# Memory attention of layer 1: two sequences at a time on the two halves of the partitions

**Profiler page.** The page is one execution under the profiler, slowest core; times in us unless marked ns, Lnnn a source line. Parts: engine busy times, 40 slices in busy tenths (PEclk is TensorE's granted clock), DMA queues, the critical chain, the costliest instruction groups (busy, mean ns, idle before and its releaser), DMA issues. The chain is left out here.

```text
span 1686.0 us, 17773 instructions
## 1 busy us (share of the span) xinstructions
PE 1395.7 (83%) x6346; PEld 1056.5 (63%) x6346; DVE 1187.2 (70%) x1414; ACT 647.5 (38%) x1002; POOL 495.6 (29%) x207
## 2 busy tenths in 40 slices
PE   7415998899999899899898998998957788676778
PEld 3312545578788688697796886886856754343345
DVE  6976665667877968968878779779679366443443
ACT  2114555433543443534524434534333413231211
POOL 1930000212723614525327127136165200010000
PEclk9657889899999999999999998998988889787889
DMA  6000002021011010010010110100220311325510
GB/s 242 1 0 0 22 23 84 23 109 37 9 48 29 10 56 18 18 56 9 28 56 9 40 35 9 47 27 9 78 94 19 140 48 44 119 74 161 159 44 11
DMA packets 23263, 86.28 MB, mean 51 GB/s; under 512 B 1912, under 2 KB 2024, under 8 KB 21240
## 3 DMA queue, kind: packets, MB, share of 16 engines
q1 hardware_dynamic: 23216, 85.66, 15.4%
HBM read 79.69 MB, written 5.96 MB: 51 GB/s over the span
## 5 line engine op out<-in xcount | busy, mean ns | idle before, releaser
L618 POOL TENSOR_TENSOR Sx<-Sx,Mb 125x896 f32<-125x896 f32 x96 | 256.2, 2704 | 40.5 <-ACT Mb L879 40.5
L1216 PE MATMUL PS<-Ph,ctxn_high 125*128 125x448 f32 x384 | 155.1, 404 | 72.8 <-DVE Pl L1866 65.9
L784 ACT ACTIVATE sqx<-PS 125x512 f32<-125x512 f32 x192 | 107.9, 596 | 222.1 <-DVE kss L1827 136.0
L1866 DVE TENSOR_TENSOR Pl<-Sx,Ph 125x896 fp32r<-125x896 f32 x96 | 169.8, 1769 | 13.4 <-ACT Ph L801 10.3
L595 POOL TENSOR_TENSOR ctxn_low<-ctxn_raw,ctxn_high 125x768 fp32r<-125x768 f32 x32 | 70.2, 2195 | 340.4 <-ACT ctxn_high L777 340.4
L1216 PE MATMUL PS<-wkh,ctxT_high 128*125 128x512 f32 x384 | 155.7, 406 | 3.8 <-ACT sqx L784 2.6
L1827 DVE TENSOR_REDUCE kss<-sqx 125x4 f32<-125x512 f32 x192 | 122.6, 680 | 44.9 <-ACT sqx L784 40.2
L1217 PE MATMUL PS<-wkl,ctxT_high 128*125 128x512 f32 x384 | 153.6, 400 | 0.0
L1218 PE MATMUL PS<-wkh,ctxT_low 128*125 128x512 f32 x384 | 153.2, 399 | 0.0
L1218 PE MATMUL PS<-Ph,ctxn_low 125*128 125x448 f32 x384 | 148.9, 388 | 0.0
L1217 PE MATMUL PS<-Pl,ctxn_high 125*128 125x448 f32 x384 | 148.8, 388 | 0.0
(11 more groups left out here) (310 smaller groups left out, 2720.9 us busy)
## 6 DMA issues: line engine op xcount, KB each, us to landing
ctxT_raw<-in_ctxT SPq DMA_DIRECT2D x32, 375.0 KB, 3.0
ctxn_raw<-in_ctxn SPq DMA_DIRECT2D x32, 375.0 KB
e_ctxT<-in_ctxT SPq DMA_DIRECT2D x8, 1500.0 KB, 23.0
e_ctxn<-in_ctxn SPq DMA_DIRECT2D x8, 1500.0 KB
wproj_raw<-in_wproj SPq DMA_DIRECT2D x2, 2048.0 KB, 11.3
qx_d<-qxTi SPq DMA_DIRECT2D x4, 896.0 KB, 3.8
qxb<-qx_d SPq DMA_DIRECT2D x8, 448.0 KB, 6.5
wx_q<-in_wx_q SPq DMA_DIRECT2D x1, 2048.0 KB, 12.6
```

Of the source, the lines that this page charges most:

```text
L618: pool.tensor_tensor(Sx[:, t, :], Sx[:, t, :], Mb[0:TP, :], ALU.subtract)\
L784: act.activation(sqx[:, k, :], PS[0:TP, 2 * (t % 2) + k, :], ACT.Square)\
L1216: pe.matmul(out, high, rhs_high, start=start, stop=False)
L1866: dve.tensor_tensor(Pl[:, t, :], Sx[:, t, :], Ph[:, t % PRING, :].bitcast(F32), ALU.subtract)\
```

**Timings so far.**

| | us |
|---|---|
| median of 3 runs (lowest to highest) | 1688.89 (1686.23 to 1691.06) |
| span of the profiled execution | 1686.0 |
| PE busy in the span | 1395.7 (83%) |
| DVE busy in the span | 1187.2 (70%) |
| the queries' turn (L393) that opens the sublayer starts | 1479.66 |
| the last readout product ends | 1625.66 |
| idle time of PE before the score products (L1514), ended by the load of `e_ctxT` | 29.3 |

**Computes.**

```python
def _L1_xattn_ref(hidden_states, memory_tokens, memory_mask):
    B, S, D = hidden_states.shape
    scale = 1.0 / jnp.sqrt(jnp.asarray(D, hidden_states.dtype))
    scores = jnp.einsum('bsd,bmd->bsm', hidden_states, memory_tokens) * scale
    neg_inf = jnp.asarray(-1e+30, scores.dtype)
    scores = jnp.where(memory_mask[:, None, :], scores, neg_inf)
    attn = jax.nn.softmax(scores, axis=-1)
    readout = jnp.einsum('bsm,bmd->bsd', attn, memory_tokens)
    valid_b = jnp.any(memory_mask, axis=-1)
    out = jnp.where(valid_b[:, None, None], readout, jnp.zeros_like(readout))
    return out
...
x = x + _L1_attn_ref(_layernorm(x, axis=-1), ...)
x = x + _L1_xattn_ref(_layernorm(x, axis=-1), ctx_2048, mask_BxS2_bk0)
x = x + _L1_ffn_ref(_layernorm(x, axis=-1), ...)
```

**Modification.** Four steps of two sequences replace eight steps of one. The even sequence of a pair stands on partitions 0 to 55, the odd one on 64 to 119, with rows of zeros between (`e_q`). Each product of scores or readout is still made for one sequence, but it writes its own half of PSUM's partitions, and the products of the two sequences follow each other by turns. `e_ctxT` and `e_ctxn` have two buffers of a pair each. The masks of all sequences are loaded earlier (after the projection stage instead of right before the sublayer's first loads), by a broadcast to 64 partitions for each half. The mask is applied by its additive form alone, the sum of the exponentials comes from ScalarE's accumulator, the count of the mask is made on all partitions after the layer norm, the queries are written by ScalarE straight from PSUM, and the rows of a pair are put in place by one product instead of two. The code of the steps is unrolled. Runs of removed lines are cut; they stand in the functions above.

```diff
     put("tri", ((s // N == n // N) & (s <= n)).astype(np.float32))
-    put("second", np.eye(N, PAIR, N))
+    put("place", np.concatenate([np.eye(ROWS, PAIR)[:N], np.zeros((ROWS - N, PAIR)), np.eye(ROWS, PAIR, N)[:N],
+                                 np.zeros((ROWS - N, PAIR))]))
...
@@ -276,18 +278,19 @@
 
         memory = ExitStack()
         sy = place(memory)
-        e_ctxn = sy("e_ctxn", [TP, 2, NCH, CH, C]); e_ctxT = sy("e_ctxT", [P, 2, NCH, CT, CH * TP])
-        masku = sy("masku", [TP, B, TT], U8); maskf = sy("maskf", [TP, B, TT])
-        mask_row = sy("mask_row", [N, B * SC], U8);
-        mcount = sy("mcount", [TP, B]); valid = sy("valid", [P, B])
+        e_ctxn = [sy("e_ctxn0", [TP, 2, NCH, CH, C])]
+        e_ctxT = [sy("e_ctxT0", [P, 2, NCH, CT, CH * TP])]
+        mask8 = sy("mask8", [P, NP, SC], U8)
+        mask_add = sy("mask_add", [P, SC]); mask_count = sy("mask_count", [P, NP])
+        unset = sy("unset", [P, 1])
+        e_q = sy("e_q", [P, CT, B, ROWS])
         late = ExitStack()
         sl = place(late)
-        e_q = sl("e_q", [P, 2, CT, N])
-        mask_own = sl("mask_own", [N, NCH * CH * TP]); mask_add = sl("mask_add", [N, NCH, CH * TP])
-        unset = sl("unset", [N, 1])
-        e_S = sl("e_S", [N, 2, NCH, CH * TP])
-        e_PT = sl("e_PT", [TP, 2, TT // 2, N]); e_max = sl("e_max", [N, 2]); e_Z = sl("e_Z", [N, 2])
-        e_r = sl("e_r", [N, 1]); e_O = sl("e_O", [N, B, C])
+        e_S = sl("e_S", [P, 2, SC])
+        e_PT = sl("e_PT", [TP, TT, P]); e_max = sl("e_max", [P, 2]); e_Z = sl("e_Z", [P, NP])
+        e_r = sl("e_r", [P, NP]); e_O = sl("e_O", [P, NP, C])
+        e_ctxT.append(sl("e_ctxT1", [P, 2, NCH, CT, CH * TP]))
+        e_ctxn.append(sl("e_ctxn1", [TP, 2, NCH, CH, C]))
         late.close()
         moe = ExitStack()
         sm = place(moe)
@@ -527,27 +530,29 @@
             sp.dma_start(wf_ug[:], a["wf_ug"]).then_inc(S["ld_wf"], 16)
             sp.dma_start(wf_d[:], a["wf_d"]).then_inc(S["ld_wf"], 16)
 
+            sp.wait_ge(S["p_used"], NH)
+            for s in range(2):
+                sp.dma_start(mask8[s * ROWS:(s + 1) * ROWS].rearrange("p i t -> p (i t)"),
+                             a["mask_rows"][s].partition_broadcast(ROWS)).then_inc(S["ld_mask"], 16)
             sp.wait_ge(S["f_had_ps"], 12)
-            sp.dma_start(masku[:], a["mask"]).then_inc(S["ld_mask"], 16)
-            sp.dma_start(mask_row[:], a["mask_row"].partition_broadcast(N)).then_inc(S["ld_mask"], 16)
-
-            def by_sequence(name, b):
-                x = a[name][b] if isinstance(b, int) else a[name][bass.ds(b, 1)].rearrange("o c p k t -> (o c) p k t")
-                return x.rearrange("c p k t -> p c k t") if name == "ctxT" else x.rearrange("c p t k -> p c t k")
-
-            def memory_loads(b, s):
-
-                wait(sp, "e_scores", b - 1)
-                sp.dma_start(e_ctxT[:, s], by_sequence("ctxT", b)).then_inc(S[f"ld_e_ctxT{s}"], 16)
-                wait(sp, "e_pv", b - 1)
-                sp.dma_start(e_ctxn[:, s], by_sequence("ctxn", b)).then_inc(S[f"ld_e_ctxn{s}"], 16)
-
-            for b in range(3):
-                memory_loads(b, b % 2)
-            with sp.Fori(1, B // 2 - 1) as pair:
+
+            def memory_loads(j):
+
+                if j == 1:
+                    sp.wait_ge(S["rows_ready"], TURNS.index("e") + 1)
+                if j >= 2:
+                    sp.wait_ge(S["e_scores"], j - 1)
                 for s in range(2):
-                    memory_loads(2 * pair + s + 1, (s + 1) % 2)
-            memory_loads(B - 1, 1)
+                    sp.dma_start(e_ctxT[j % 2][:, s], a["ctxT"][2 * j + s].rearrange("c p k t -> p c k t"))\
+                      .then_inc(S[f"ld_e_ctxT{j % 2}"], 16)
+                if j >= 2:
+                    sp.wait_ge(S["e_pv"], j - 1)
+                for s in range(2):
+                    sp.dma_start(e_ctxn[j % 2][:, s], a["ctxn"][2 * j + s].rearrange("c p t k -> p c t k"))\
+                      .then_inc(S[f"ld_e_ctxn{j % 2}"], 16)
+
+            for j in range(NP):
+                memory_loads(j)
             sp.wait_ge(S["out_ready"], 2)
             sp.dma_start(out, y[:]).then_inc(S["stored"], 16)
             sp.wait_ge(S["stored"], 16)
@@ -633,28 +638,9 @@
             pool_sequence(B - 1, True, False)
             for j in range(4, 8):
                 low_weights(j)
...
+            pool.wait_ge(S["p_used"], NH)
+            pool.memset(unset[:], -1e30)
+            pool.memset(e_q[:, :, :, N:ROWS], 0.0).then_inc(S["e_cleared"], 1)
 
 
         @block.scalar
@@ -975,46 +961,38 @@
                 act.wait_ge(S["h_inv_ps"], f + 1)
                 act.copy(vT1[:, f, :], PS[:, f, 0:TOK]).then_inc(S["h_inv"], 1)
 
+            def additive_mask(j):
+
+                wait(act, "e_masked", j)
+                act.activation(mask_add[:], mask8[:, j, :], ACT.Identity, bias=unset[:], scale=1e30)\
+                   .then_inc(S["e_mask_add"], 1)
+
+            act.wait_ge(S["ld_mask"], 32)
+            act.wait_ge(S["e_cleared"], 1)
+            additive_mask(0)
             act_rsqrt(act, link, "e_ln", PAIR, NP)
...
+            for h in range(CT):
+                act.wait_ge(S["turned"], CT * TURNS.index("e") + h + 1)
+                act.copy(e_q[:, h, :, 0:N], PS[:, h, 0:TOK].rearrange("p (b n) -> p b n", n=N))\
+                   .then_inc(S["kept"], 1)
+
+            def memory_exp(j):
+                act.wait_ge(S["e_max"], j + 1)
+                act.activation(e_S[:, j % 2], e_S[:, j % 2], ACT.Exp, bias=e_max[:, j % 2:j % 2 + 1],
+                               accum_out=e_Z[:, j:j + 1]).then_inc(S["e_exp"], 1)
+
+            def keep_turned_exps(j):
+                for q in range(3):
+                    act.wait_ge(S["e_pT_ps"], 3 * j + q + 1)
+                    wait(act, "e_pv", j)
+                    act.copy(e_PT[:, 4 * q:4 * q + 4, :], PS[0:TP, 4 + q, :].rearrange("p (t n) -> p t n", n=P))\
                        .then_inc(S["e_pT"], 1)
 
...
+            for j in range(NP):
+                memory_exp(j)
+                if j + 1 < NP:
+                    additive_mask(j + 1)
+                keep_turned_exps(j)
 
             act_rsqrt(act, link, "f_ln", PAIR, NP)
             act_keep_turned(act, "f", yT)
@@ -1493,65 +1471,50 @@
 
             pe_turn_rows(pe, "e", y)
             pe.wait_ge(S["kept"], CT * (TURNS.index("e") + 1))
...
+            def memory_scores(j):
+
+                pe.wait_ge(S[f"ld_e_ctxT{j % 2}"], 32 * (j // 2 + 1))
+                wait(pe, "e_masked", j)
                 for c in range(NCH):
-                    if c == NCH - 1:
-                        ready_to_turn(b - 1)
                     for h in range(CT):
-                        last = pe.matmul(PS[0:N, c, 0:CH * TP], e_q[:, s, h, :], e_ctxT[:, s, c, h, :],
-                                         start=(h == 0), stop=(h == CT - 1))
+                        for s in range(2):
+                            last = pe.matmul(PS[s * ROWS:(s + 1) * ROWS, c, 0:CH * TP], e_q[:, h, 2 * j + s, :],
+                                             e_ctxT[j % 2][:, s, c, h, :], start=(h == 0), stop=(h == CT - 1))
                 last.then_inc(S["e_scores"], 1)
 
...
+            def turn_exps(j):
+
+                pe.wait_ge(S["e_exp"], j + 1)
+                wait(pe, "e_pT", 3 * j)
+                for q in range(3):
+                    for t in range(4 * q, 4 * q + 4):
+                        last = pe.transpose(PS[0:TP, 4 + q, (t % 4) * P:(t % 4 + 1) * P],
+                                            e_S[:, j % 2, t * TP:(t + 1) * TP], ident)
                     last.then_inc(S["e_pT_ps"], 1)
 
-                pe.wait_ge(S[f"ld_e_ctxn{s}"], (b // 2 + 1) * 16 if isinstance(b, int) else (b - s) * 8 + 16)
-                wait(pe, "e_O", b - 1)
+            def memory_readout(j):
+
+                pe.wait_ge(S[f"ld_e_ctxn{j % 2}"], 32 * (j // 2 + 1))
+                wait(pe, "e_O", j)
                 for t in range(TT):
-                    if t % 6 == 0:
-                        pe.wait_ge(S["e_pT"], 2 * b + t // 6 + 1)
-                    last = pe.matmul(PS[0:N, 6 + s, 0:C], e_PT[:, t // 6, t % 6, :], e_ctxn[:, s, t // CH, t % CH, :],
-                                     start=(t == 0), stop=(t == TT - 1))
+                    if t % 4 == 0:
+                        pe.wait_ge(S["e_pT"], 3 * j + t // 4 + 1)
+                    for s in range(2):
+                        last = pe.matmul(PS[s * ROWS:(s + 1) * ROWS, 7, 0:C], e_PT[:, t, s * ROWS:(s + 1) * ROWS],
+                                         e_ctxn[j % 2][:, s, t // CH, t % CH, :], start=(t == 0), stop=(t == TT - 1))
                 last.then_inc(S["e_pv"], 1)
 
...
+            memory_scores(0)
+            for j in range(NP):
+                if j + 1 < NP:
+                    memory_scores(j + 1)
+                turn_exps(j)
+                memory_readout(j)
+
+            pe.wait_ge(S["e_O"], NP)
```

(90 more changed lines are left out.)

**After the run.** Run time went down by 1.7%.

| | before | after |
|---|---|---|
| median (lowest to highest), us | 1688.75 (1686.23 to 1691.06, 4 runs) | 1658.45 (1656.81 to 1659.51, 4 runs) |
| ratio | | 0.9827, 95% interval 0.9806 to 0.9847 |
| span of the profiled execution | 1686.0 | 1657.7 |
| start of the queries' turn that opens the sublayer | 1479.66 | 1478.33 |
| start of the turn that opens the feed-forward | 1636.80 | 1605.73 |

The kernel is 30.3 us faster. Between the two profiled spans the difference is 28.3 us, and it splits like this: 1.3 us ahead of the sublayer, 29.7 us in it, and 2.8 us given back behind it.

The account below looks back on a forecast made before the run. The prediction took memory loads to bound the kernel where the change acts. 28.4 us from the earlier loads plus 1.8 us from the placing product made 30 us less: 1659 us, 8 times in 10 between 1648 and 1671.

Parts of the forecast that it names:

- The main cause: Loads of the memory attention: the whole second pair goes out at 1479.6 us, where the steady stream started from 1508.15.
- The pace stays: Loads of the memory attention: a pair of sequences still needs about 37 us, three pairs ending at about 1591.9 us.
- Why the pace is so slow: Loads in the sublayer: e_ctxn goes over about five of 16 engines at 127 GB/s, and e_ctxT queues behind it.
- The last readout: End of the sublayer, after the last load: 5.3 us with halves at once, 10.7 by turns, ending at 1597 to 1603.
- The passes and copies of VectorE and GpSimd: In the sublayer: the removed VectorE passes, mask copies and sums were hidden behind the loads and bring almost nothing.
- The new count of the mask: On VectorE, early in the sublayer: it should hide behind the first scores.
- One placing product instead of two: Placing a pair's rows in the sublayer: saves half of 3.72 us, entered in the sum as 1.8 us.
- The way to a slower kernel: Sublayer buffers free once per pair, halves by turns, no overlapping load: 37 + 25 us per pair, about 1730 us; slower 0.04.
- The two readouts that release the e_ctxn buffers: Readouts of pairs 0 and 1, needed for refills: ready by about 1528 and 1555 us, before the engines run dry.

**Why the prediction was right.**

**The main cause.** The memory attention runs at the pace of its loads before and after, 37 to 38 us for each pair of sequences, and the change made the kernel faster because that stream of loads starts earlier. In the kernel before, the DMA engines were never without loads between 1511 and 1616 us, so their pace was already the limit, though TensorE's work stood in the chain of waits there. With buffers for two pairs, the second pair's loads go out when the layer norm is done, at 1478.3 us; before, one load went out at 1490.8 and the steady stream began at 1508.2. When those loads alone were held back, by 16.0 us, the sublayer grew by 16.6 us and the kernel took 1677.5 us instead of 1658.5. Counted from the start of the sublayer, the last load landed 136.6 us in before and 110.9 us in after: 25.7 of the 29.7 us that the sublayer lost. The other 4.0 us are the shorter end behind the last load. With the two sequences made one after the other, and the old passes of the mask and the sums put back, about 26 of the 30 us of gain remained.

**The pace stays.** The prediction took 37.4 us per pair from the profile of before, and that held. The starts of the scores of the second, third and fourth pair lay 37.9 and 37.6 us apart after, and the three pairs of loads took 110.9 us against the 112.3 reckoned. They ended at 1589.2, against 1591.9; 1.3 us of this is that the rows of the layer norm were ready sooner.

**Why the pace is so slow.** The prediction read from a DMA share of 0.32 that the 125-partition loads of e_ctxn use about five of the 16 engines, and that the 128-partition loads queue behind them there. With each such load split in 112 and 13 partitions the share rose to 1.0, a pair took 23.8 us instead of 37.6, and the kernel took 1625.5 us. The runs show that the shape of these transfers sets the pace. The number of engines was not counted itself, and that the 128-partition loads queue behind the others on the same engines was not shown by itself. By the Trainium skill, "DMA: Bandwidth & Descriptors", section "Why a DMA increments its semaphore by 16 and not by 1", a load issued by SyncE runs on the largest number of engines up to 16 that divides the slowest dimension of both sides. An estimate by this rule gives 5 for 125 partitions, 16 for 112 and 13 for 13; the trace agrees, with 0.32, close to 5/16, and with 1.0 after the split.

**The last readout.** The readout of the last pair, which no load covers, was priced at 5.3 us if the products of the two sequences run at once and at 10.7 if by turns. It took 7.15 us, side by side, after 8.7 us of idle time and at a granted clock of 0.75; the same products took 5.40 us in each of the three pairs before it, in the first of them at 1.00. The last readout ended at 1596.4, and 1597 was forecast: the readout took 1.8 us more than forecast and the loads were done 2.7 us sooner, which nearly cancelled.

**How much of the number was luck.** The forecast was 1659 us, 30 us less, and 1658.45 was measured, 30.3 us less. For the sublayer the mechanism was right, and the forecast of its last readout was within 1 us, by the two errors that nearly cancelled. The feed-forward behind it was put at no change and took 2.8 us more. Between the two profiled executions the gain is therefore 28.3 us, 2 us less than between the medians; the profiled execution of the kernel after was the slowest of its four. So the sum is good to 2 or 3 us, and a miss of 0.6 us is in part luck.

**The passes and copies of VectorE and GpSimd bring almost nothing.** This held. With the old passes of VectorE put back on top of a kernel that makes its two sequences by turns, the sublayer took 129.4 instead of 129.6 us. The copies of GpSimd were not put back, so of them this is only argued. The new count of the mask takes 6.39 us of VectorE, but it ran beside the turn of the queries and the first scores: it started at 1478.20 and ended at 1484.6, and the first scores ended at 1487.4.

**One placing product instead of two.** The products that put the rows of a pair in place were forecast to save 1.86 us; they took 2.00 instead of 3.72 us, 1.72 us less.

**The way to a slower kernel did not come about.** It supposed that the refill of a buffer waits for the whole work of a pair, with no load in flight, which would have given 1730 us. The work of a pair takes 14 us in the changed kernel, while 24 us of loads are still in flight, and even with the two sequences by turns the scores of the third and the fourth pair started 38.2 us apart. The two readouts that release the e_ctxn buffers were reckoned to end by about 1528 and 1555; they ended at 1503.4 and 1541.4, and by turns still at 1514.4 and 1548.4. So these times were reckoned too late, and side by side or not explains only 7 to 11 us of it. It cost nothing, as loads were still in flight at each of them.

**What was not forecast.** The feed-forward behind the sublayer took 52.0 us instead of 49.2, and the part ahead of the sublayer was 1.3 us shorter. The granted clock shows where the 2.8 us lie. These are windows (window, length, busy us of PE, PEld, DVE, ACT and POOL, granted clock, DMA share, GB/s) of the kernel before, over the first products of the feed-forward and over its last ones:

```profile
1639.10:1650.00 10.90, 10.83 (x25) 5.49 (x26) 2.48 (x4) 1.34 (x4) 0.00 (x0) 0.86 0.00 0
...
1667.00:1681.10 14.10, 14.05 (x64) 11.22 (x64) 1.40 (x3) 0.00 (x0) 0.00 (x0) 1.00 0.00 1
```

and of the kernel after:

```profile
1608.10:1619.00 10.90, 10.89 (x22) 5.35 (x23) 2.48 (x4) 1.27 (x2) 0.00 (x0) 0.76 0.00 0
...
1637.00:1652.80 15.80, 15.74 (x64) 12.30 (x64) 1.41 (x3) 0.00 (x0) 0.00 (x0) 0.89 0.00 0
```

The same 64 products took 15.8 us at a mean granted clock of 0.89 instead of 14.1 us at 1.00, and the first stretch was at 0.76 instead of 0.86. Before, TensorE had been busy for 20.3 of the 21 us ahead of the last placing products; after, it was idle for 8.7 us, busy for 7.1, and busy for 3.7 of the following 11.7. But this idle time does not explain it. With the two sequences by turns TensorE was busy for 21.1 of the 21.7 us ahead of the placing products, as in the kernel before, and the first stretch still ran at 0.73, the last 64 products still took 15.8 us at 0.89, and the part took 52.3 us. What lowers the clock there stays open.

**What to carry to other kernels.**

Where every engine waits for loads, first find the pace of the loads and the moment the stream starts: here work taken off the engines turned mostly into idle time, while a start of the stream 16.0 us later made the sublayer 16.6 us longer. Then compare the DMA share with the rate: here the share stood at 0.32 with loads still outstanding, and cutting their 125 partitions in 112 and 13 was worth 33 us, more than the whole change. Read where the last load lands and how long the work behind it is: here that sum gave 1597 us for the end of the last readout, and 1596.4 was measured.

**What the runs showed of the hardware.**

Two products that write the two halves of PSUM's partitions ran side by side, float32 and with different moving data: the readout of a pair took 5.40 us interleaved and 9.77 us with one sequence after the other, 1.81 times as much, and the scores 5.28 us (in the kernel with the split loads) and at best 9.08 us, 1.72 times, all at a granted clock of 1.00. The Trainium skill, "TensorE: Matmul & The Clock Gate", section "Part 3: Packing small matmuls — row/col tiling", says that matmuls on different column groups of the array run at the same time, and the trace agrees. Behind four loads of 1500 KB, issued together, the issue of the next two took 19.2 us on SyncE's queue. Loads of 125 partitions moved 127 to 129 GB/s at a DMA share of 0.32, and the same bytes cut in 112 and 13 partitions, together with loads of 128 partitions, 258 to 277 GB/s at a share of 1.0. The sum over 6000 uint8 per partition took 6.39 us, 1.07 ns for each element, about what a float32 element cost (1716 ns for 1500, 1.14 ns each).
